# In the last quarter of a cross-attention, ternary pieces start four steps later and GpSimd adds finished units

## The diff under test

The six pieces of part 3 begin at steps 8j + 4 of the part instead of 8j. Stage Qb then falls on e = 7 (before: 3), Qc on e = 1 (5), Qd on 2 (6), Qe on 3 (7), Qf on 4 (0) and Qg on 7 (3). The add of a finished unit to o in part 3 is issued by GpSimd, as it was already in parts 0 to 2; VectorE keeps the scaled copy from PSUM to oN.

```diff
-    ternary_begin.update({(PARTS - 1) * STEPS + 8 * j: PIECES - LAST_PIECES + j for j in range(LAST_PIECES)})
+    ternary_begin.update({(PARTS - 1) * STEPS + 8 * j + 4: PIECES - LAST_PIECES + j for j in range(LAST_PIECES)})
...
                     nc.vector.tensor_tensor(heads(oN[:, :]), heads(ps_turn[:, :]), over_heads(rtotal[:, i, :]),
                                             ALU.mult).then_inc(oN_done, 1)
-                    dve.wait_ge(oN_done, unit + 1)
-                    dve.wait_ge(o_scaled, unit + 1)
-                    nc.vector.tensor_tensor(o[:, i, :], o[:, i, :], oN[:, :], ALU.add).then_inc(joined, 1)
...
-                elif what == "J" and part < PARTS - 1:
+                elif what == "J":
                     unit = part * UNITS + i
-                    pool.wait_ge(alpha_done, unit + 1)
-                    nc.gpsimd.tensor_tensor(heads(o[:, i, :]), heads(o[:, i, :]), over_heads(alpha[:, unit % 2, :]),
-                                            ALU.mult).then_inc(o_scaled, 1)
+                    if part < PARTS - 1:
+                        pool.wait_ge(alpha_done, unit + 1)
+                        nc.gpsimd.tensor_tensor(heads(o[:, i, :]), heads(o[:, i, :]), over_heads(alpha[:, unit % 2, :]),
+                                                ALU.mult).then_inc(o_scaled, 1)
                     pool.wait_ge(o_scaled, unit + 1)
                     pool.wait_ge(oN_done, unit + 1)
                     nc.gpsimd.tensor_tensor(o[:, i, :], o[:, i, :], oN[:, :], ALU.add).then_inc(joined, 1)
```

## The program it belongs to

```python
q = _rmsnorm(hidden @ Wq + bq)           # 16 heads of 128
k = _rmsnorm(context @ Wk + bk)          # 4 heads, 4096 rows of context
v = context @ Wv + bv
probs = softmax(q @ k.T * scale + mask)
x = x + (probs @ v) @ Wo
...
def ternary_quant(w):                    # groups of 64, bf16
    scale = clip(mean(abs(w_g)), 1e-08, None)
    w_hat = clip(round(w_g / scale), -1, 1) * scale
    return w + stop_gradient(w_hat - w)
```

## The kernel as it stood

| what | value |
|---|---|
| time, median of 3 runs | 889.14 us (lowest 888.98) |
| profiled execution | 887.53 us, span 885.8 us on the slowest core |
| spans of the eight cores | 879.1 to 885.8 us, granted clock 0.991 to 0.996 |
| TensorE busy | 846.7 us (96%) |
| VectorE busy | 625.0 us (71%) |
| ScalarE busy | 492.3 us (56%) |
| GpSimd busy | 413.5 us (47%) |

### Profiler output for the unedited kernel

The page is one execution under the profiler, slowest core; times in us unless marked ns, Lnnn a source line. Parts: engine busy times, 40 slices in busy tenths (PEclk is TensorE's granted clock), DMA queues, the critical chain, the costliest instruction groups (busy, mean ns, idle before and its releaser), DMA issues. The chain is left out here.

```text
span 885.8 us, 14746 instructions; the slowest of 8 cores (879.1 to 885.8 us)
## 1 busy us (share of the span) xinstructions
PE 846.7 (96%) x4926; PEld 671.4 (76%) x4926; DVE 625.0 (71%) x1456; ACT 492.3 (56%) x1016; POOL 413.5 (47%) x446
## 2 busy tenths in 40 slices
PE   8879999999999999999999999999999999999997
PEld 6657777787787777777877777778787778777785
DVE  4675678889557788886577888865779788752443
ACT  3355278777342787773427877734277667631411
POOL 1357227777446277764472777744704432310012
PEclk9999999999999999999999999999999999999989
DMA  9615223223210232241112232411122232220820
GB/s 223 228 60 163 64 72 96 81 64 119 73 47 31 78 92 85 64 123 68 37 42 78 77 91 72 122 69 30 50 66 90 90 113 67 53 104 1 250 84 7
DMA packets 42203, 75.83 MB, mean 86 GB/s; under 512 B 4560, under 2 KB 16848, under 8 KB 41104
## 3 DMA queue, kind: packets, MB, share of 16 engines
q1 hardware_dynamic: 42128, 74.89, 28.0%
HBM read 64.26 MB, written 10.62 MB: 85 GB/s over the span
## 5 line engine op out<-in xcount | busy, mean ns | idle before, releaser
L998 DVE TENSOR_TENSOR x_pT_lo<-x_ps_pT,x_pT_hi 128x512 fp32r<-128x512 f32 x256 | 176.0, 688 | 70.3 <-ACT x_pT_hi L820 64.8
L630 PE MATMUL x_ps_s<-x_kT_hi,x_q 128*128 128x512 f32 x496 | 207.2, 422 | 2.7 <-DVE x_max_mid L982 2.1
L820 ACT CAST x_pT_hi<-x_ps_pT 128x512 fp32r<-128x512 f32 x256 | 149.9, 586 | 107.6 <-PE x_ps_oT L655 97.9
L643 PE MATMUL x_ps_pT<-all_ident,all_p 128*128 128x128 f32 x1024 | 155.1, 274 | 5.8 <-DVE x_pT_lo L998 5.3
L643 PEld LDWEIGHTS x_ps_pT<-all_ident,all_p 128*128 128x128 f32 x1024 | 124.5, 140 | 45.5 <-DVE x_pT_lo L998 14.1
L805 ACT ACTIVATE all_p<-all_p,x_max_new 128x1024 f32<-128x1024 f32 x128 | 147.6, 1154 | 11.2 <-DVE x_max_new L982 11.2
L655 PE MATMUL x_ps_oT<-x_pT_hi,x_v_hi 128*128 128x512 f32 x256 | 121.6, 475 | 1.0 <-ACT x_oT L826 1.0
L630 PEld LDWEIGHTS x_ps_s<-x_kT_hi,x_q 128*128 128x128 f32 x496 | 93.8, 189 | 24.9 <-DVE x_max_new L982 3.3
L1173 POOL TENSOR_TENSOR x_tdelta<-x_tscale,x_tabs 128x512 bf16<-128x512 bf16 x48 | 57.9, 1207 | 96.7 <-DVE x_tscale L1004 96.2
L655 PE MATMUL x_ps_oT<-x_pT_lo,x_v_hi 128*128 128x512 f32 x256 | 101.1, 395 | 0.0
L982 DVE CUSTOM_DVE_ANT_0 all_p<-x_ps_s,all_mask,x_max_mid 128x512 f32<-128x512 f32 x120 | 88.8, 741 | 17.4 <-PE x_ps_s L630 17.4
(11 more groups left out here) (228 smaller groups left out, 1692.3 us busy)
## 6 DMA issues: line engine op xcount, KB each, us to landing
x_q<-q_dram SPq DMA_DIRECT2D x30, 512.0 KB, 4.3
all_tw<-in_ffn_w SPq DMA_DIRECT2D x48, 256.0 KB, 2.9
x_c_in<-in_context SPq DMA_DIRECT2D x32, 256.0 KB, 3.1
ternary_dram<-x_tr SPq DMA_DIRECT2D x48, 128.0 KB, 3.0
all_p<-in_Wq SPq DMA_DIRECT2D x4, 1024.0 KB, 13.5
q_dram<-x_q SPq DMA_DIRECT2D x8, 512.0 KB, 3.0
all_mask<-in_mask SPq DMA_DIRECT2D x8, 512.0 KB, 7.1
x_c_in<-in_Wo SPq DMA_DIRECT2D x8, 512.0 KB, 4.0
```

What stands on the lines that cost most here:

```text
L630: last = nc.tensor.matmul(s_banks[score_bank(rank)][:, :], q[:, unit % 2, a, r * P:(r + 1) * P], b[:, u // QT, c * BANK:(c + 1) * BANK], s ...
L643: last = nc.tensor.transpose(ps_pT[n % 2][:, r * P:(r + 1) * P], p[:, u % 2, r, e * P:(e + 1) * P], ident[:, :])
L820: nc.scalar.copy(pT_hi[:, n % 2, :], ps_pT[n % 2][:, :]).then_inc(pT_hi_done, 1)
L998: nc.vector.tensor_tensor(pT_lo[:, n % 2, :], ps_pT[n % 2][:, :], f32(pT_hi[:, n % 2, :]), ALU.subtract).then_inc(pT_lo_done, 1)
```

## Timing with the edit

The edit cost 0.73% of the run time.

The changed kernel took 894.51 us (median; lowest 894.32) where the kernel before took 889.06 us: a ratio of 1.0073, 95% interval 1.0049 to 1.0097. Times are medians of all runs, ratios are taken from fast runs alone: one of the four runs of the kernel before was slow (983.19 us). The profiled execution has a span of 892.5 us on its slowest core against 885.8 us, and the mean span of the cores rose from 882.2 to 887.8 us. The forecast was 886 us.

The account below looks back on a forecast made before the run. TensorE was taken to bound part 3: waits removed of about 2.0 us at the bank, 1 to 1.5 at the scores and 0.5 at the last join but one, less about 1 for the compare, gave -3 us, 886.0 us, range 882.0 to 889.5.

Parts of the forecast that it names:

- What bounds the kernel: Part 3, 660 to 785 us: TensorE bounds, busy 23.0 to 24.5 of every 25 us; only its stalls, about 5.7 us, can be won.
- The gain at the shared bank: Bank ps_turn in part 3: ternary sum moved ahead of the join frees the transpose, about 2.0 us over five units.
- the scores: Score reductions on VectorE where a unit is joined: TensorE waits 0.92 us at 674.9; 1 to 1.5 us removed in sum.
- The add on GpSimd hides: Part 3 joins: the add takes 1.29 us on Pool, but its reader is three steps later; no cost in the last unit.
- The shift costs only the moved compare: Join's step in part 3: the only loss counted was the moved compare, +0.33 us there, about 1 us in sum.
- The compare: The 1.02 us tkeep on VectorE moves into the join's step in the add's place: +0.33 us there.
- The rival forecast: Compare ahead of short-step score reductions stalls TensorE 1 us more per unit, in five, than the bank returns: 892 us; no separate chance.
- Stalls were priced one to one: TensorE in part 3, at granted clock 1.00: the sum of its waits removed was taken as time saved, -3 us.

## Looking back

### Why the prediction was wrong: same-time work on two engines was priced as if each ran alone

The main cause of the slowdown (894.51 us against 889.06, ratio 1.0073) is that VectorE's splits of output weights into a high and a low half, which read two operands from SBUF, and GpSimd's elementwise operations hold each other up when they meet, and that the change made them meet. With GpSimd's three products of each of the last six ternary pieces cut to 2 columns and nothing else touched, the changed kernel took 886.90 us (ratio 0.9993, 0.9980 to 1.0005), 7.6 us less, and the stretch from the first to the last join of a finished unit to the output took 119.7 instead of 126.6 us on core 5.

- **What bounds the kernel: right.** TensorE was taken to be the bound of part 3, the last quarter, with VectorE's crowded steps around the join as what stops it. All added waits of TensorE are waits for VectorE.
- **The gain at the shared bank: right in kind, too large in size.** It was said that the ternary sum, moved ahead of the join, stops delaying the transpose of the joined unit, and the waits removed there and at the scores were put at 3.5 to 4 us. The idle ahead of the transposes' weight loads fell from 4.4 to 0.8 us. But with the products cut to 2 columns the third, fifth and sixth intervals between joins are 0.7, 0.9 and 0.3 us shorter than before the change and the fourth is not shorter at all (18.88 against 18.82 us); that is 1.9 us, adds off VectorE included, where no split is held. In the first two intervals splits are still held, and what they would have gained isn't known.
- **The add on GpSimd hides: right for its reader, wrong as a whole.** Its result is never waited for: where no split is near, the interval of 12.33 us fell to 12.02. But in the first two intervals a split starts 0.1 us after it and takes 1.71 to 1.77 us instead of 0.68. With the add alone moved to GpSimd the kernel took 889.56 us, ratio 1.0018 (1.0002 to 1.0034).
- **The shift costs only the moved compare: the step that failed.** The sum had one loss, +0.33 us per unit for the compare of 1.02 us in a short step, and no term for GpSimd's products, three operations of 1.16 us, that the later start of the pieces (the shift) moved into steps 4 and 5 of a unit, beside the splits. With the shift alone the kernel took 891.97 us, ratio 1.0041 (1.0022 to 1.0060). With shift and add together GpSimd's run is four operations long, and six splits on core 5 take 1.50 to 1.77 us. All sixteen together take 16.9 instead of 10.9 us, so that VectorE lost 6.0 us in its most crowded steps, as much as the adds had freed (5.5 us).
- **The compare: mis-sized, for the same reason.** In its new place it takes 0.42 us. The 1.02 us read from the kernel before was itself a collision: it began at 684.40, while GpSimd scaled o from 684.10 to 685.14. The sum wasn't true to itself here either: 0.33 us in each of five units are 1.65 us, and it took off about 1. The rival forecast, a slowdown to 892 us, named this compare as the cause. The direction came true, the cause did not.
- **Stalls were priced one to one: wrong.** Each core had two stalls of about 2 us before the output product, and on each core TensorE's clock fell after one or two of its long stalls. On core 5 the granted clock went to 0.50 (1.2 GHz) at 723 us for more than three microseconds, after a stall of 2.04 us that ended at 722.2. The same interval took 22.3 us with the fall and 20.7 us without, on another core; over three such intervals one fall cost 1.4 to 1.6 us. Neither part of the change alone did this: with the shift alone the longest wait was 1.7 us, with the add alone 1.2 us, and the clock stayed at 1.00 in part 3.

Of the slowdown, 4.6 us lie between the first and the last join on most cores (120.4 to 125.0 us): 3.0 us of intervals without a fall of the clock, and 1.5 us for one fall. The mean span of the cores rose by 5.5 us, 4.8 us of it in this stretch. The rest lies half ahead of the first join and half behind the last and has no cause shown; the first join begins anywhere from 668 to 676 us in both kernels.

The Trainium skill, "SBUF — State Buffer", section "Who interferes with whom", states that a VectorE instruction with two SBUF inputs contends with a GpSimd instruction that reads SBUF, and that the ports they share are an exclusive lock. The traces agree: the splits, with both inputs in SBUF, take 0.68 us alone and up to 1.77 us beside GpSimd. The low half of the probabilities has one input in PSUM and takes 0.69 us at most, though some of these lie wholly beside GpSimd's work. From 640 to 800 us on core 5 it has this line in the changed kernel:

```profile
L998 DVE TENSOR_TENSOR x_pT_lo<-x_ps_pT,x_pT_hi x64: 652/691/693, 647.9 to 793.9; 128x512 fp32r<-128x512 f32 x64
```

When the splits were moved to steps mostly without products, the changed kernel took 886.45 us (ratio 0.9993, 0.9964 to 1.0022) and the kernel before with the same move 885.07 us (0.9982, 0.9967 to 0.9996). A second effect of the shift shows there: the small loads of the next stage wait for the last piece, and two cores stood still for them in the last unit, whose interval took 16.02 and 14.09 us instead of 12.25. With these loads released earlier the change and the moved splits together took 884.28 us, ratio 0.9963 (0.9948 to 0.9977), and no core stood still; its lead over 885.07 us is within the noise.

### What to carry to other kernels

Before work is moved in time or from VectorE to GpSimd, list what both engines do in the same steps: here operations of VectorE with two SBUF operands were slowed beside a busy GpSimd (0.68 to 1.77 us), and those with a PSUM operand were not (0.69 us). The spread of one instruction's duration (here 426/743/1062 ns for the compare in the kernel before) tells of such a collision before anything is changed; price the moved instruction by its minimum and look for what it will meet. A stage that is moved later also takes along everything that waits for its last piece, and a stall of TensorE of some 2 us can cost its clock as well, here 1.4 to 1.6 us more.

### What the runs showed of the hardware that was not expected

- The hold is mutual, and the later one to begin is the one held. All six slow splits of core 5 began 0.04 to 0.21 us after an operation of GpSimd and ended 0.54 to 0.55 us after its end, as if 0.55 of their 0.68 us had still been to do by then. A GpSimd product that began while a split ran took 1.60 to 1.62 us instead of 1.16. In the kernel before two splits that began 0.16 us ahead of GpSimd (718.76 and 757.15) kept their 0.68 us, and GpSimd's operation took 1.55 us.
- The clock's fall depended on more than the length of one stall. After join 1 a stall of 1.59 us on core 5 left the clock at 1.00, and so did one of 1.75 us on core 2, while on core 3 one of 1.79 us before 676.7 us was followed by 0.55 and 0.59 from 677 to 681 us. Two stalls of 2.0 to 2.1 us before the output product came on every core; yet each core but core 5 had only one fall in part 3, after join 1, 3 or 5, and core 5 had two. Cores 1 and 3, whose clock fell after join 1, kept it at 1.00 after both stalls of 2.0 us. What decides is not shown.
